# Linear attention stage: transposes ahead of a group's first scores, query product behind them, and VectorE's query and output work ahead of its masks

## The chip, the cores and the metric

One core of a Trainium2 chip runs the whole program. The metric is the time of the device in microseconds (us), the median of several executions. The engines are TensorE (PE, with its weight loads as PEld), VectorE (DVE), ScalarE (ACT), GpSimd (POOL) and SyncE (SP), which issues the copies by DMA.

## The reference

The input x is 32 sequences of 128 tokens with 128 features, and a context of the same shape goes with it. Four blocks follow each other, each added to x behind a gate: softmax attention, a mixture of experts, a causal linear attention, and an MLP with weights of +1 and -1. The change lies in the third block. What it computes is this (the features are split into 16 heads of 8):

```python
Q = (layernorm(x) @ Wq + bq); K = (ctx @ Wk + bk); V = (ctx @ Wv + bv)      # per head
q, k = elu(Q) + 1, elu(K) + 1
def step(carry, xs):                   # over the tokens
    Si, Zi = carry
    q, k, v = xs
    Si = Si + einsum('bhd,bhk->bhdk', k, v)
    Zi = Zi + k
    num = einsum('bhd,bhkd->bhk', q, Si)
    return (Si, Zi), num / (q * Zi + 1e-6)
x = x + tanh(g) * (V_lin @ Wo + bo)
```

## The kernel before, in words

The 32 sequences are worked in 8 groups of four. A tile of 128x512 floats holds one group. The linear attention is written without the recurrence: for each head the scores of all pairs of tokens are queries times values, what lies above the diagonal is set to zero, and the masked scores weigh the keys. Denominators are the query times the running sum of keys, by a product with a triangular matrix (`triT`).

The order is written out by hand, per engine, and the engines meet through semaphores. Each engine has a function `linear_group(n, g, u, t)`. In one call two groups are in work at once: group g is in its scores, and group n = g + 1 is being prepared. `attention_schedule` calls it with (n=0, g=None), (1, 0), then three trips of a loop with two calls each, (2, 1) to (7, 6), and at last (None, 7). A call with a group g has eight slots, p = 0 to 7. I call a call "the round of g".

What a slot does for group g: PE writes two score tiles of 128x512 into PSUM (`scores(p)`, L1254). DVE masks and evicts the even one in a single multiplication by `triT` (`weigh(p)`, L1127). ACT copies the odd one (L586), and POOL masks the copy (`mask_causal`, L653 and L655). Two slots later PE multiplies both with the keys (`weigh_keys`, L1632). The four PSUM tiles of the scores are used in a ring, so scores(p) waits until slot p-2 is evicted. POOL's queue in a round is: mask of slots 0, 1, 2, then `phi_q` (L778), mask 3, `xb_add` (L686, residual plus output bias of group g-1), mask 4, `phi_k` (L786), mask 5, `power` (L663, L665: the standard deviation's inverse and the shift of the layer norm), mask 6, mask 7.

What the slots carry besides, for group n: PE transposes the normalised tokens `xn` into M0 (`next_transposed`, L1235), which waits for ACT's `ln_norm` of the round before (L333). ACT copies them to `xnT` (`linear_t`, L491). PE multiplies by Wq1 (L1591) and the context by Wv1 (L1593). DVE takes the negative part of the queries (`queries_min`, L1135), ACT the positive part (`queries_max`, L569), then the upper halves of the values (`values_high`, L574). `q_hi` (ACT L539) and `queries_low` (DVE L1158) split the finished queries into two float16 parts. SP then copies them by DMA from `QS` to `Qst` (L303, through L253), and `scores(0)` of the next round waits for those copies. The layer norm of group n + 1 starts at slot 5: `ln_stats` on DVE (ends in L828), `power` on POOL, `ln_norm` on ACT as the last thing of slot 7 (L333 into `xn`).

For group g-1 the round does the end: DVE inverts the denominators (L1109, two halves), normalises (L1116), PE multiplies by Wo1 (`linear_out`, L1671), and DVE adds the result to X (`add_y4`, L1098). Key sums are PE L1605, read by DVE L1104 and L1106.

## Time and profile before

| | us |
|---|---|
| median of 3 runs (687.77 to 691.2) | 688.29 |
| profiled execution, its own time | 685.73 |
| its span, first to last instruction | 683.8 |
| of it the linear attention's rounds 0 to 6, first scores of group 0 to first scores of group 7 | 119.9 |
| round 7 and the first MLP product, up to 585.13 | 19.4 |

The 119.9 us are the stretch from 445.83 to 565.73. The mean granted TensorE clock of the execution was 0.934 of full speed. In the rows, times are starts in us from the start of the span, followed by a duration in us. A group of instructions that stands in one row has its first start and the time to its last end. Ends are modelled, so neighbouring rows of an engine can overlap by some 0.1 us, and the distance from start to start is the better measure.

### The profile page before, as it was taken

The numbers are of one execution on the slowest core, as the hardware profiler recorded it, in microseconds if no ns is written. First come the engines' busy times: TensorE is split into PE (matmuls) and PEld (weight loads), VectorE is DVE, ScalarE is ACT, GpSimd is POOL, SyncE is SP. The second block draws the span as 40 slices with busy tenths as digits, with TensorE's granted clock in tenths as the row PEclk, the third lists the DMA queues.
The fourth block names the chain that finished last, engine by engine and source line by source line (L and its number), as shares of the span: only waits on it lengthen the run. The fifth ranks groups of instructions, "written<-read, shape, count | busy, mean of one in ns | idle before, by whom it ended". The sixth has DMA issues, their size and how long they took to land. (4 is left out here: it accounts for less than half of the span.)

```text
span 683.8 us, 17400 instructions
## 1 busy us (share of the span) xinstructions
PE 561.7 (82%) x6074; PEld 314.9 (46%) x6090; DVE 520.1 (76%) x1220; ACT 403.0 (59%) x768; POOL 385.6 (56%) x541
## 2 busy tenths in 40 slices
PE   3578788888667799899899989577788886899996
PEld 1345565555544333434434323245555554455554
DVE  3577778767547689889889788469979998676754
ACT  3347768777575556656656544466656665365652
POOL 6445655656458477777777778357756676101000
PEclk9978999999666999999999999889988999899999
DMA  6382333311010000000000000233323330000001
GB/s 173 92 191 70 81 81 82 75 30 46 1 35 1 0 1 2 0 0 0 0 0 0 0 1 0 56 89 81 87 49 77 74 86 10 0 21 26 25 22 32
DMA packets 30153, 29.00 MB, mean 42 GB/s; under 512 B 4179, under 2 KB 26625, under 8 KB 30097
## 3 DMA queue, kind: packets, MB, share of 16 engines
q1 hardware_dynamic: 28256, 25.84, 15.2%
q0 software_dynamic: 976, 2.21, 1.4%
q8 instruction: 36, 0.59, 0.3%
q10 hardware_dynamic: 864, 0.20, 0.2%
q14 instruction: 21, 0.16, 0.1%
HBM read 9.10 MB, written 2.10 MB: 16 GB/s over the span
## 5 line engine op out<-in xcount | busy, mean ns | idle before, releaser
L742 POOL TENSOR_SCALAR_AFFINE_SELECT Eq<-Eq 128x512 f32<-128x512 f32 x128 | 78.6, 638 | 74.2 <-ACT Eq L437 74.1
L763 POOL TENSOR_TENSOR QS<-Eq,QS 128x512 f16<-128x512 f32 x64 | 72.9, 1158 | 39.3 <-ACT QS L499 39.1
L437 ACT ACTIVATE Eq<-PB 128x512 f32<-128x512 f32 x128 | 69.7, 601 | 32.9 <-PE PB L1348 32.6
L925 DVE TENSOR_REDUCE rowmax<-PA 128x4 f32<-128x512 f32 x86 | 57.1, 685 | 31.9 <-PE PA L1339 18.6
L763 POOL TENSOR_TENSOR KS<-Eq,KS 128x512 f16<-128x512 f32 x64 | 73.0, 1156 | 12.7 <-ACT KS L499 12.0
L663 POOL TENSOR_TENSOR rstd<-veps,halfneg 128x4 f32<-128x4 f32 x33 | 33.4, 1014 | 77.7 <-DVE veps L828 77.7
L499 ACT CAST QS<-Eq 128x512 f16<-128x512 f32 x64 | 38.7, 616 | 53.2 <-DVE Eq L1058 46.2
L333 ACT ACTIVATE xn<-X,shift,rstd 128x128 f32 (+1 forms) x132 | 54.1, 483 | 14.5 <-POOL shift L665 14.4
L1058 DVE TENSOR_TENSOR Eq<-XN2T,PB 128x512 f32<-128x512 f32 x80 | 53.6, 678 | 9.0 <-PE PB L1515 6.0
L1058 DVE TENSOR_TENSOR Eq<-XN2T,PA 128x512 f32<-128x512 f32 x80 | 53.6, 677 | 8.2 <-PE PA L1515 8.2
L1381 PE MATMUL PO<-Eq,Vpad 128*32 128x128 f32 x1024 | 48.0, 306 | 11.7 <-ACT Oraw L422 7.7
L499 ACT CAST KS<-Eq 128x512 f16<-128x512 f32 x64 | 39.1, 616 | 22.8 <-DVE Eq L1058 22.8
L1235 PE MATMUL M<-idf,xn 128*128 128x128 f32 x128 | 23.5, 315 | 17.1 <-ACT xn L333 17.0
L653 POOL TENSOR_TENSOR Eq<-Eq,triT 128x4 f32<-128x4 f32 x48 | 12.4, 258 | 43.7 <-ACT Eq L586 43.6
L925 DVE TENSOR_REDUCE rowmax<-PO 128x4 f32<-128x512 f32 x42 | 28.8, 685 | 10.6 <-PE PA L1339 10.6
L1381 PEld LDWEIGHTS PO<-Eq,Vpad 128*32 128x32 f32 x1024 | 25.8, 117 | 23.5 <-issue 5.5
L1632 PE MATMUL PO<-Eq,Vpad 128*32 128x128 f32 x768 | 33.5, 287 | 1.5 <-POOL Eq L655 1.2
L617 ACT ACTIVATE Kst<-PB 128x512 f16<-128x512 f32 x32 | 18.3, 596 | 26.0 <-PE PB L1691 24.5
L1331 PE MATMUL PA<-later_keys,later_rows 32*128 32x128 bf16 x344 | 27.9, 233 | 6.9 <-DVE rowmax L925 6.8
L1550 PE MATMUL PO<-Eq,We 128*128 128x512 f32 x64 | 33.3, 602 | 0.1
L655 POOL TENSOR_SCALAR_AFFINE_SELECT Eq<-Eq 128x508 f32<-128x508 f32 x48 | 31.7, 661 | 0.0
L1547 PE MATMUL PO<-QS,Qst 128*128 128x512 f16 x64 | 24.5, 383 | 7.5 <-POOL QS L763 6.8
(272 smaller groups left out, 1629.3 us busy)
## 6 DMA issues: line engine op xcount, KB each, us to landing
Qst<-QS SPq DMA_DIRECT2D x64, 128.0 KB, 2.7
Kst<-KS SPq DMA_DIRECT2D x64, 128.0 KB, 2.7
ctxg<-in_ctxT SPq DMA_DIRECT2D x17, 256.0 KB, 3.0
out_x<-X SPq DMA_DIRECT2D x8, 256.0 KB, 2.3
We<-in_We POOLq DMA_DIRECT2D x1, 1280.0 KB, 10.8
X<-in_x SPq DMA_DIRECT2D x1, 512.0 KB, 4.5
Qst<-mT SPq DMA_DIRECT2D x32, 8.0 KB
k<-in_k POOLq DMA_DIRECT2D x1, 256.0 KB, 4.3
```

The lines of the kernel that those rows point to most:

```text
L333: last = nc.scalar.activation(xn[:, b, :], src[:, b, :], ACT.Identity, bias=shift[:, b:b + 1], scale=rstd[:, b:b + 1])
L437: nc.scalar.activation(Eq[c % NE][:, :, :].rearrange("s q t -> s (q t)"), PB[c % 2][:, :], ACT.Exp)\
L499: nc.scalar.copy(xs_hi[e % SPAN], xs[e % 4]).then_inc(S["xs_high"], 1)
L655: return g_.affine_select(out=e[:, :, 0:T - 1], in_=e[:, :, 0:T - 1], compare_op=ALU.is_ge, fill=0.0, base=0, pattern=[[0, PLACES], [1, T ...
L663: g_.tensor_tensor(rstd[:, :], veps[:, :], halfneg[:, :], ALU.pow).then_inc(S["ln_pow"], 1)
L742: g_.affine_select(out=Eq[c % NE][:, :, :], in_=Eq[c % NE][:, :, :], compare_op=ALU.is_ge, fill=0.0, base=0, pattern=[[0, QUADS], [1, T]], ...
L763: g_.tensor_tensor(xs_lo[e % SPAN], xs[e % 4], xs_hi[e % SPAN], ALU.subtract).then_inc(S["xs_low"], 1)
L925: v.reduce_max(rowmax[:, b, i, :], PA[c % 3][:, :].rearrange("t (q s) -> t q s", q=QUADS), AX.X)\
L1058: v.tensor_tensor(xs[e % 4], group(XN2T, g, W), RING[e % 4][:, :], ALU.mult)\
L1381: last = mm(PO0[32 * q:32 * q + 32, cols_of(2 * (i // 3) + place)], Vpad[n % BUFS][:, b, PLACES * q + i, :], Eq[c % NE][:, q, :], start=i ...
L1550: mm(PO0[:, :], We[:, e, :], xs[e % 4], start=False, stop=e == E - 1).then_inc(S["xs_used"], 1)
L1632: last = mm(PO[ug][32 * q:32 * q + 32, cols_of(b)], Vpad[ug][:, b, 4 * q + i, :], E4[m % NE4][:, q, :], start=i == 0, stop=i == PLACES - 1 ...
```

## The change

Five things move inside a round of `linear_group`. Nothing is added or left out, and the MLP, the experts and the softmax attention keep their code.

- PE: `next_transposed` goes from behind scores(0) and weigh_keys to the front of slot 0. `queries_values` is split: the query product goes from slot 1 to the end of slot 0, the value product stays in slot 1.
- ACT: `linear_t` goes ahead of slot 0's copy, `queries_max` ahead of slot 1's copy. `values_high` stays behind that copy.
- DVE: `queries_min` goes ahead of weigh(1), `queries_low` ahead of weigh(4), `add_y4` ahead of weigh(6).

```diff
--- before.py
+++ after.py
@@ -578,6 +578,10 @@
                     nc.scalar.activation(zexp["q"], zmin["q"], ACT.Exp).then_inc(S["q3_exp"], 1)
 
                 for p in range(8):
+                    if p == 0 and n is not None and not known(n, 1):
+                        linear_t(n, n + 1)
+                    if p == 1 and n is not None:
+                        queries_max()
                     if g is not None:
                         c = 2 * p + 1
                         act.wait_ge(S["p4b_odd"], g * 8 + (p + 1))
@@ -589,10 +593,7 @@
                         if p == 4:
                             ln_norm(0, LN4, None, None)
                         continue
-                    if p == 0 and not known(n, 1):
-                        linear_t(n, n + 1)
                     if p == 1:
-                        queries_max()
                         values_high()
                     if p == 2:
                         queries_exp()
@@ -1159,10 +1160,14 @@
                      .then_inc(S["q3_lo"], 1)
 
                 for p in range(8):
+                    if p == 4 and n is not None:
+                        queries_low()
+                    if before and p == 6:
+                        add_y4(g - 1)
+                    if p == 1 and n is not None:
+                        queries_min()
                     if g is not None:
                         weigh(p)
-                    if p == 1 and n is not None:
-                        queries_min()
                     if p == 2 and n is not None:
                         values_low()
                     if p == 3 and n is not None:
@@ -1170,14 +1175,10 @@
                         keys_min()
                     if before and p < 2:
                         invert(u, 2 * p, 2 * p + 2)
-                    if p == 4 and n is not None:
-                        queries_low()
                     if before and p == 2:
                         normalise4(g - 1, u)
                     if p == 5 and n is not None:
                         ln_stats(n + 1, n + (LN3 + 1))
-                    if before and p == 6:
-                        add_y4(g - 1)
                     if p == 6 and n is not None:
                         denominators(n, u)
                     if n is None:
@@ -1582,13 +1583,15 @@
                 ug = 1 - u
                 jn = 1 if t is None else t + 2
                 jg = (1 if known(g, 1) else GROUPS // 2) if t is None else (t + 1 if u == 0 else t + 2)
-                def queries_values():
+                def queries():
                     pe.wait_ge(S["t3_ready"], n + 1)
                     if known(n, 1):
                         pe.wait_ge(S["x2_ready"], GROUPS)
                     else:
                         pe.wait_ge(S["k3_sum"], n)
                     mm(M1[:, :], Wq1[:, :], xnT[:, :], start=True, stop=True).then_inc(S["q3_ps"], 1)
+
+                def values():
                     pe.wait_ge(S[f"ctx1_in{u}"], jn * 16)
                     mm(M0[:, :], Wv1[:, :], ctxg[u][:, :], start=True, stop=True).then_inc(S["v3_ps"], 1)
 
@@ -1634,20 +1637,23 @@
                         last.then_inc(S["p4_pv"], 1)
 
                 if g is None:
-                    queries_values()
+                    queries()
+                    values()
                     keys()
                     key_sums()
                     return
                 for p in range(8):
+                    if p == 0 and n is not None:
+                        next_transposed()
                     scores(p)
                     if p >= PAIRS_BEHIND:
                         weigh_keys(g, ug, p - PAIRS_BEHIND)
                     elif not known(g, 1):
                         weigh_keys(g - 1, u, 8 + p - PAIRS_BEHIND)
                     if p == 0 and n is not None:
-                        next_transposed()
+                        queries()
                     if p == 1 and n is not None:
-                        queries_values()
+                        values()
                     if p == 2 and n is not None:
                         keys()
                     if p == 4 and not known(g, 1):
```

PE, start of a loop round (the unconditional branch of the loop is just ahead). L1254 are the scores, L1632 the weighing of the keys, L1235 the transposes of `xn`, L1591 the query product. Before:

```order
L1619 ISA
L1254 MATMUL PB<-Qst,Kst 128x128 x8
L1626 ISA
L1632 MATMUL PO<-Eq,Vpad 32x128 x8
L1610 REGISTER_ALU
L1611 REGISTER_ALU
L1235 MATMUL M<-idf,xn 128x128 x4
L1254 MATMUL PA<-Qst,Kst 128x128 x8
L1626 REGISTER_ALU
L1632 MATMUL PO<-Oraw,Vpad 32x128 x8
L1586 REGISTER_ALU
L1591 MATMUL M<-xnT,Wq 128x512
```

The same place of the changed kernel, whose lines have other numbers (L1236 transposes, L1255 scores, L1635 weighing, L1592 query product):

```order
L1614 REGISTER_ALU
L1236 MATMUL M<-idf,xn 128x128 x4
L1620 ISA
L1622 ISA
L1255 MATMUL PB<-Qst,Kst 128x128 x8
L1629 ISA
L1635 MATMUL PO<-Eq,Vpad 32x128 x8
L1587 REGISTER_ALU
L1592 MATMUL M<-xnT,Wq 128x512
L1255 MATMUL PA<-Qst,Kst 128x128 x8
L1629 REGISTER_ALU
L1635 MATMUL PO<-Oraw,Vpad 32x128 x8
```

The transposes now stand ahead of both score tiles of slot 0, and the query product ahead of slot 1's.

ACT, the same place. L586 (L590 in the changed kernel) copies an odd score tile, L491 copies the transposed tokens, L569 is `queries_max`, L574 `values_high`. Before, with the semaphores that each waits for:

```order
L585 ISA [waits p4b_odd]
L586 COPY Eq<-PB 128x512 [waits p4_pv]
L488 REGISTER_ALU
L490 REGISTER_ALU [waits t3_ps]
L491 COPY xnT<-M 128x512 [waits q3_ps]
L583 REGISTER_ALU
L585 REGISTER_ALU [waits p4b_odd]
L586 COPY Eq<-PA 128x512 [waits p4_pv]
L569 ACTIVATE XN2T<-M,cols 128x512 [waits q3_phi,q3_min]
L324 ISA [waits v3_ps]
L574 ACTIVATE KS<-M,cols 128x1024 [waits stacked0_quad2,stacked0_quad3,stacked0_quad1,stacked0_quad0]
```

The changed kernel:

```order
L490 REGISTER_ALU [waits t3_ps]
L491 COPY xnT<-M 128x512 [waits q3_ps]
L587 ISA
L589 ISA [waits p4b_odd]
L590 COPY Eq<-PB 128x512 [waits p4_pv]
L569 ACTIVATE XN2T<-M,cols 128x512 [waits q3_phi,q3_min]
L587 REGISTER_ALU
L589 REGISTER_ALU [waits p4b_odd]
L590 COPY Eq<-PA 128x512 [waits p4_pv]
L324 ISA [waits v3_ps]
L574 ACTIVATE KS<-M,cols 128x1024 [waits stacked0_quad2,stacked0_quad3,stacked0_quad1,stacked0_quad0]
```

The copy of slot 1 now stands between `queries_max` and `values_high`, where it stood ahead of both.

DVE, slots 0 and 1 of a round. L1127 (L1128) is weigh, L1109 (L1110) a half of the inversion, L1135 (L1136) `queries_min`. Before:

```order
L1127 TENSOR_TENSOR Eq<-PB,triT 128x512
L1109 RECIPROCAL den<-den 128x256
L1124 REGISTER_ALU
L1126 REGISTER_ALU
L1127 TENSOR_TENSOR Eq<-PA,triT 128x512
L1132 REGISTER_ALU
L1134 REGISTER_ALU
L1135 TENSOR_SCALAR XN2T<-M,cols 128x512
L1109 RECIPROCAL den<-den 128x256
```

The changed kernel:

```order
L1128 TENSOR_TENSOR Eq<-PB,triT 128x512
L1110 RECIPROCAL den<-den 128x256
L1133 REGISTER_ALU
L1135 REGISTER_ALU
L1136 TENSOR_SCALAR XN2T<-M,cols 128x512
L1125 REGISTER_ALU
L1127 REGISTER_ALU
L1128 TENSOR_TENSOR Eq<-PA,triT 128x512
L1110 RECIPROCAL den<-den 128x256
```

`queries_min` has changed places with slot 1's mask. The first half of the inversion is still ahead of both.

## Rows read from the trace of the kernel before

**Rows 1.** The page, busy time of each engine over the whole span

```profile
PE 561.7 (82%) x6074; PEld 314.9 (46%) x6090; DVE 520.1 (76%) x1220; ACT 403.0 (59%) x768; POOL 385.6 (56%) x541
```

**Rows 2.** Busy time by round; behind POOL the granted clock, DMA share, GB/s

```profile
445.83:462.10 16.27, 13.54 (x184) 8.04 (x185) 10.98 (x26) 10.65 (x21) 9.33 (x18) 0.85 0.35 84
...
479.12:496.97 17.85, 13.37 (x225) 8.77 (x225) 16.10 (x31) 11.84 (x25) 12.14 (x22) 1.00 0.32 77
496.97:515.23 18.26, 16.23 (x224) 10.40 (x225) 15.06 (x30) 10.16 (x20) 10.98 (x20) 0.82 0.30 72
...
549.39:565.73 16.34, 13.37 (x225) 8.77 (x225) 15.54 (x31) 11.24 (x24) 11.81 (x22) 1.00 0.28 65
```

**Rows 3.** PE in order of time, round 6 (start, us, instruction, idle before it)

```profile
549.39 0.40 PE L1254 MATMUL PB<-Qst,Kst 32*128 32x128 f16 x8 [1.06 <-DMA Qst<-QS]
...
550.29 0.66 PE L1235 MATMUL M<-idf,xn 128*128 128x128 f32 x4
...
551.78 1.12 PE L1591 MATMUL M<-xnT,Wq 128*128 128x512 f32 x2
...
562.65 1.16 PE L1605 MATMUL M<-triT,phiK 128*128 128x128 f32 x8 [0.81 <-POOL phiK L786]
...
564.06 0.65 PE L1632 MATMUL PO<-Eq,Vpad 128*32 128x128 f32 x16
565.73 0.40 PE L1254 MATMUL PB<-Qst,Kst 32*128 32x128 f16 x8 [1.02 <-DMA Qst<-QS]
```

**Rows 4.** DVE in order of time, round 6

```profile
549.91 0.69 DVE L1127 TENSOR_TENSOR Eq<-PB,triT 128x512 f32<-128x512 f32 x1 [0.30 <-PE PB L1254]
550.52 1.74 DVE L1109 RECIPROCAL On<-On 128x256 f32<-128x256 f32 x1
...
552.94 0.75 DVE L1135 TENSOR_SCALAR XN2T<-M,cols 128x512 f32<-128x512 f32 x1
...
559.55 1.17 DVE L1158 SCALAR_TENSOR_TENSOR QS<-phiQ,QS 128x512 f16<-128x512 f32 x1
...
562.69 0.15 DVE L828 TENSOR_TENSOR veps<-veps,mv 128x4 f32<-128x4 f32 x1
...
566.14 0.69 DVE L1127 TENSOR_TENSOR Eq<-PB,triT 128x512 f32<-128x512 f32 x1 [0.15 <-PE PB L1254]
```

**Rows 5.** SP, the copies of the queries of round 6

```profile
560.79 2.50 SPq L253 DMA_DIRECT2D Qst<-QS  x4
```

**Rows 6.** ACT in order of time, round 6

```profile
550.99 0.58 ACT L491 COPY xnT<-M 128x512 f32<-128x512 f32 x1 [0.49 <-PE M L1235]
551.47 0.59 ACT L586 COPY Eq<-PA 128x512 f32<-128x512 f32 x1
553.73 0.69 ACT L569 ACTIVATE XN2T<-M,cols 128x512 f32<-128x512 f32 x1 [1.67 <-DVE XN2T L1135]
...
564.75 1.65 ACT L333 ACTIVATE xn<-X,shift,rstd 128x128 f32 x4
```

**Rows 7.** POOL in order of time, round 6

```profile
558.72 1.45 POOL L686 TENSOR_TENSOR XB<-X,bo 128x512 f32<-128x512 f32 x1
...
561.33 1.26 POOL L786 TENSOR_TENSOR phiK<-XN2T 128x512 f32<-128x512 f32 x1
...
563.32 1.01 POOL L663 TENSOR_TENSOR rstd<-veps,halfneg 128x4 f32<-128x4 f32 x1
```

**Rows 8.** ACT, the layer norm at the end of rounds 0, 2 and 3

```profile
461.39 1.65 ACT L333 ACTIVATE xn<-X,shift,rstd 128x128 f32<-128x128 f32 x4
...
494.49 1.65 ACT L333 ACTIVATE xn<-X,shift,rstd 128x128 f32 x4
...
514.91 1.65 ACT L333 ACTIVATE xn<-X,shift,rstd 128x128 f32 x4
```

**Rows 9.** DVE, round 0, where POOL has no xb_add

```profile
456.46 0.69 DVE L1158 SCALAR_TENSOR_TENSOR QS<-phiQ,QS 128x512 f16<-128x512 f32 x1 [0.24 <-ACT QS L539]
```

**Rows 10.** PE, the first scores of round 3

```profile
496.97 0.40 PE L1254 MATMUL PB<-Qst,Kst 32*128 32x128 f16 x8 [2.53 <-DMA Qst<-QS]
```

## The prediction, made before the changed kernel was run

> **What bounds the kernel now.** I read three views, in this order. The page's first part [rows 1] names no single bound: PE is busy 82% of the span and DVE 76%. So I read the busy time round by round, from the start of one round's scores(0) to the next [rows 2]. The seven rounds take 119.9 us. Round 6, with the clock at full speed all through, takes 16.34 us. DVE is busy 15.5 to 16.1 us in such a round and PE 13.4. So in these rounds DVE has next to nothing left. The reader is to see as well that not every round is like this one: round 2 takes 17.85 us, and round 3 takes 18.26 at a mean granted clock of 0.82. Rounds 1 to 6 take 565.73 - 462.10 = 103.63 us, 5.6 more than six times 16.34. The third view is round 6 engine by engine, in order of time [rows 3 to 7]. Below, S0 is the start of a round's scores(0), and times are from there (S0 = 549.39).
>
> What starts a round now? PE waits 1.02 to 1.06 us for the DMA of the queries [rows 3]. Its chain is: `queries_low` ends on DVE at 559.55 + 1.17 = 560.72, the copies are issued over 2.5 us from 560.79 [rows 5], and scores(0) starts at 565.73, 5.0 us after the end of `queries_low`. DVE itself would be free for the next mask only 0.15 us before it gets it [rows 4]. So two loops are nearly tied: the copies, and DVE's own work. A faster DMA chain alone would give some 0.15 us a round.
>
> Where are the transposes? They need `xn`. ACT starts the last normalisation at 564.75 and ends it at 566.40 [rows 6]: 17.01 after S0, and 0.67 AFTER the next scores(0). The same transposes stand at S0 + 0.90 in the order of before [rows 3], so `xn` comes just in time for them there. This is what the change turns around.
>
> **The change part by part.**
>
> *Transposes ahead of scores(0).* The four take 0.59 from start to start of what follows (0.66 as a row) [rows 3]. Had `xn` been there, they would lie inside the 1.02 us wait for the copies, and cost nothing. But it isn't. The new order makes scores(0) wait for the end of `xn` (S0 + 17.01), about 0.08 until PE has it, and 0.59 of transposes: S0 + 17.68, where the old order has 16.34. As a first reading that is 1.34 us a round. Behind the waiting transposes stand scores(0), the last two weighings of the group before, and the query product, and DVE, ACT and POOL wait for these. The cover for this wait is what DVE has left over, 0.15 us; DVE stands idle for the rest.
>
> *Does the chain to `xn` become shorter?* It now starts at S0, so I follow it. weigh(0) starts at 0.52, the inversion at 1.13, and its 1.74 less the usual 0.08 of overlap puts what follows at 2.79. Before, weigh(1) stood there, and `queries_min` started at 552.94, or 3.55 [rows 4]. Now `queries_min` starts at 2.79. Its input is ready: transposes done at S0, xnT at about S0 + 0.69 (0.70 from the transposes' start to ACT's copy and 0.58 for the copy) [rows 3, 6], the query product at 0.90, and 1.16 later its result (552.94 - 551.78) [rows 3, 4], at 2.06. That gains 0.76. But ACT now has slot 1's copy between `queries_max` and `values_high`, 0.48 by start to start (551.47 - 550.99) [rows 6]; before, that copy was done at 551.47 + 0.59, long ahead of `queries_max`. So `values_high`, slot 2's copy, POOL's mask of it and `phi_q` all come 0.76 - 0.48 = 0.28 earlier. POOL has no gap from there to `power`, so `phi_k` comes 0.28 earlier as well, and with it the key sums, scores(7), ACT's last copy and `xn`: its end moves from 17.01 to 16.73. The next scores(0) is then at 16.73 + 0.08 + 0.59 = 17.4.
>
> *`queries_low` ahead of weigh(4).* It would start at about 9.45 instead of 10.16. That makes the copies earlier, at S0 + 15.7 to 16.1 in place of 16.34, which is worth nothing once scores(0) waits for `xn`. Its price is uncertain. In round 0, without `xb_add` on POOL, it took 0.69 [rows 9]. In round 6 it was issued while `xb_add` ran (558.72 to 560.17) and took 1.17, ending 0.55 after that one [rows 4, 7]. If it always ends 0.55 to 0.6 after `xb_add`, whose start also moves by 0.28 at most, then the earlier place gains nothing for it, and weigh(4), weigh(5) and `ln_stats` come behind it: the variance (562.84, S0 + 13.45) then comes at 13.8 to 13.95, while POOL wants it at 13.65. That gives back 0.1 to 0.35 of the 0.28. Upper end: 17.75 a round. Lower end: it runs free in 0.69, and the round is 17.4. I take 17.55.
> The Trainium skill (SBUF — State Buffer, section "Who interferes with whom") says that a VectorE instruction with two SBUF inputs and a GpSimd instruction that reads SBUF exclude each other, and that the one that starts first keeps the shared pair of ports to its end. By that rule the round is at the upper end, 17.75; with ports that never conflict it would be 17.4. The trace's 1.17 against 0.69 agrees with the rule.
>
> *`add_y4` ahead of weigh(6).* It lies inside DVE's work, its inputs (`linear_out`, `xb_add`) are done by then, and the sum of the two is the same: nothing. In round 7 it moves one mask by 0.6 us ahead of DVE's last stretch, whose sum stays: nothing.
>
> *Sum at full clock.* The first round: `xn` of round 0 ends at 461.39 + 1.65 = 463.04 [rows 8]; with -0.28 + 0.67, scores(0) of round 1 comes at 463.4, 1.3 later than 462.10. Five more rounds at 17.55 bring round 6 to 551.2 (549.39 now). Round 6 itself has no transposes behind it, as no group is prepared in round 7. DVE's own work then bounds it, 16.3 as before. Scores(0) of round 7 comes at 567.5 in place of 565.73: +1.8 us. That is less than six times 1.2, because the 5.6 us that rounds 1 to 6 lose now over 16.34 are not in it.
>
> *Of these 5.6, what stays?* Round 2's 17.85 is a late DMA: its `xn` was done at 494.49 + 1.65 = 496.14 [rows 8], 17.02 after S0, while scores(0) came at 496.97. In the new order that is covered, as the copies have over 1 us of room. Round 3 is the clock: PE idled 2.53 us ahead of it [rows 10], the granted clock then has a mean of 0.82, so part of the round ran at 1.2 GHz in place of 2.4, and the chain from S0 to the end of `xn` took 516.56 - 496.97 = 19.59 us, 2.6 more than in round 6 [rows 2, 8]. In the new order PE's last work of round 6 ends at about S0 + 15.0 (564.06 + 0.65 = 564.71, less 0.28) [rows 3], and the transposes start at 17.0: an idle stretch of 2.0 us at the end of every round. Rounds with 1.02 to 1.06 us there kept the full clock, the one with 2.53 lost it. The new stretch lies between. I take two to three rounds of the six with a low clock at their start, at half to all of round 3's 2.6 us, 1.3 each at the least: 3.5 us. Ends: none, and all six rounds at 1.6 (9.6).
>
> Together +1.8 + 3.5 = +5.3 us on the profiled execution's 685.73, 0.77%. The shown runs have a median of 688.29, 2.6 above it, so I add the same to that: 693.5.
>
> **Rivals.**
>
> *No change that can be told* (within 0.5%, 3.4 us, about what a measurement of this kernel can tell from none). The same late `xn`, but PE keeps its clock: +1.0 (17.4 a round) to +2.7 (17.75), so 689.3 to 691.0. For it: 1.06 us of idle ahead of round 6 cost no clock. Against it: 2.53 us did, and the new 2.0 are nearer to that. Chance 0.34.
>
> *Faster*, one mechanism: `xn` isn't late, since ACT or POOL get to the layer norm sooner than I follow. Then the transposes fill the wait for the copies, the query product is 0.6 us earlier and the round is bound by DVE alone, 15.85 to 16.34. Six rounds of 16.34 give -5.6 us, 682.7. It decides where `xn` ends before S0 + 15.7, 1.3 us sooner than in round 6. For it: the late copies of round 2 (its `xn` was 0.83 earlier than scores(0)). Against it: `xn` hangs on POOL's queue, which only moves by 0.28. Chance 0.10.
>
> *Much slower*: the clock falls in every round. +2.7 + 9.6 = +12 us, 700. Chance 0.14 for anything over 697.
>
> *My forecast*: late `xn`, part of the rounds with a low clock, 691.7 to 697. Chance 0.42.
>
> **How the numbers follow.** Slower by over 0.5% is my forecast and the much slower case: 0.56. Same: 0.34. Faster: 0.10. The predicted time is that of the likeliest case, 693.5. The range takes in the no-change case from its bottom, a little below 689, and the forecast with most of the much slower one: 687 to 699, leaving out the 0.10 of the faster case below and some 0.08 above.
>
> **What would show it.** In the profile after: (1) the transposes wait for ACT's `xn` in rounds 1 to 6, some 2 us each, and no PE wait for the copies is left. (2) ACT `queries_max` starts about 3.6 after S0 (before 4.34), and `values_high` 1.07 after it, with slot 1's copy between them. (3) A round with full clock takes 17.4 to 17.75. (4) DVE idles over 1 us ahead of weigh(0). (5) The granted clock from 463 to 567 is below that of before. (6) Outside the linear attention nothing moves. I am wrong if `xn` gets done by S0 + 16, or if the low clock stays away altogether.

## The result: slower by 12 us, more than forecast

| | before | changed |
|---|---|---|
| median, us (lowest to highest, runs) | 688.03 (685.43 to 691.2, 4) | 699.97 (699.6 to 700.31, 4) |
| ratio, 95% interval | | 1.0171 [1.0128, 1.0215] |
| profiled execution, us (span) | 685.73 (683.8) | 699.98 (698.1) |
| seven rounds, first scores(0) to eighth, us | 119.90 | 129.12 |
| mean granted clock over the span | 0.934 | 0.914 |

(Ratios are the comparisons' own with their intervals; they differ from the quotient of the medians beside them, mostly by some 0.2%, once by 0.5%.) The sign is as forecast; 693.5 was 6.5 us too low, and the time lies 1 us above the range's top.

The page's first part says as little as it did before [rows 1]; every share is within a point of what it was:

```profile
PE 574.2 (82%) x6090; PEld 318.7 (46%) x6090; DVE 526.0 (75%) x1220; ACT 405.1 (58%) x768; POOL 386.3 (55%) x541
```

Round by round, as in [rows 2] (length, then busy time of PE, PEld, DVE, ACT, POOL; granted clock, DMA share, GB/s):

```profile
450.49:468.22 17.73, 14.49 (x186) 8.29 (x186) 10.89 (x26) 11.60 (x23) 10.17 (x20) 0.79 0.32 76
468.22:487.06 18.84, 15.00 (x226) 9.28 (x226) 16.49 (x30) 11.81 (x23) 11.83 (x21) 0.91 0.31 71
487.06:504.60 17.54, 13.43 (x227) 8.72 (x226) 15.97 (x30) 11.51 (x23) 11.80 (x21) 1.00 0.32 77
504.60:524.15 19.55, 16.39 (x225) 10.07 (x225) 16.41 (x30) 11.61 (x23) 11.87 (x21) 0.79 0.28 67
524.15:544.26 20.11, 17.08 (x226) 10.43 (x226) 16.34 (x30) 11.71 (x23) 11.87 (x21) 0.75 0.28 65
544.26:562.60 18.34, 14.51 (x226) 9.26 (x226) 16.47 (x30) 11.80 (x23) 11.81 (x21) 0.93 0.30 71
562.60:579.61 17.01, 15.13 (x222) 9.19 (x222) 15.42 (x29) 10.61 (x21) 11.12 (x20) 0.84 0.27 62
```

Only round 2 has the full clock from end to end. It is 17.54 us long, and the forecast for such a round was 17.55. The others of rounds 1 to 5 are 0.8 to 2.6 us longer than it. PE in order of time shows both kinds, round 2 and what follows it:

```profile
486.45 0.66 PE L1236 MATMUL M<-idf,xn 128*128 128x128 f32 x4 [2.02 <-ACT xn L333]
487.06 0.40 PE L1255 MATMUL PB<-Qst,Kst 32*128 32x128 f16 x8
...
487.96 1.13 PE L1592 MATMUL M<-xnT,Wq 128*128 128x512 f32 x2
...
504.01 0.65 PE L1236 MATMUL M<-idf,xn 128*128 128x128 f32 x4 [2.02 <-ACT xn L333]
504.60 0.40 PE L1255 MATMUL PB<-Qst,Kst 32*128 32x128 f16 x8
```

```profile
505.49 1.85 PE L1592 MATMUL M<-xnT,Wq 128*128 128x512 f32 x2
...
508.82 1.28 PE L1596 MATMUL M<-ctxg,Wv 128*128 128x512 f32 x2
...
523.11 1.11 PE L1236 MATMUL M<-idf,xn 128*128 128x128 f32 x4 [1.31 <-ACT xn L333]
...
525.70 2.08 PE L1592 MATMUL M<-xnT,Wq 128*128 128x512 f32 x2
```

The 1.02 us waits for the copies of the queries [rows 3] are gone; in their place stands a wait of 2.02 us for `xn`. The query product takes 1.13 us at full clock, and 1.56 to 2.08 in the five other rounds from 1 to 6, which run it wholly or in part at the lower level (1.2 GHz in place of 2.4). Over the whole stage the wait for `xn` sums to 11.7 us in seven places. It is shorter, 1.31 us, ahead of round 4, where the clock is low already: the transposes behind it take 1.11 us in place of 0.65.

DVE, ACT and POOL of round 2, as [rows 4], [rows 6] and [rows 7]; S0 is now 487.06:

```profile
487.58 0.69 DVE L1128 TENSOR_TENSOR Eq<-PB,triT 128x512 f32<-128x512 f32 x1 [1.05 <-PE PB L1255]
...
489.84 0.65 DVE L1136 TENSOR_SCALAR XN2T<-M,cols 128x512 f32<-128x512 f32 x1
...
496.42 1.57 DVE L1159 SCALAR_TENSOR_TENSOR QS<-phiQ,QS 128x512 f16<-128x512 f32 x1
...
500.56 0.15 DVE L829 TENSOR_TENSOR veps<-veps,mv 128x4 f32<-128x4 f32 x1
```

```profile
490.53 0.69 ACT L569 ACTIVATE XN2T<-M,cols 128x512 f32<-128x512 f32 x1 [2.31 <-DVE XN2T L1136]
491.12 0.58 ACT L590 COPY Eq<-PA 128x512 f32<-128x512 f32 x1
491.58 1.13 ACT L574 ACTIVATE KS<-M,cols 128x1024 f16<-128x1024 f32 x1
...
502.23 1.65 ACT L333 ACTIVATE xn<-X,shift,rstd 128x128 f32 x4
```

```profile
496.01 1.44 POOL L687 TENSOR_TENSOR XB<-X,bo 128x512 f32<-128x512 f32 x1
...
500.79 1.02 POOL L664 TENSOR_TENSOR rstd<-veps,halfneg 128x4 f32<-128x4 f32 x1 [0.17 <-DVE veps L829]
```

`queries_min` starts at S0 + 2.78, slot 1's copy sits between `queries_max` and `values_high`, and `xn` is done at S0 + 16.82. The transposes start 0.13 later.

Of the span's +14.3 us, 10.4 lie between the first query product (433.26 before, 437.25 now) and the first product of the MLP (585.13 before, 599.52 now). The other 4.0 are older than the change's stage. 3.3 of them arise at the very start, where DVE's first operation behind the loads took 5.31 us, and 1.97 before:

```profile
10.14 5.31 DVE L850 TENSOR_SCALAR Wq<-Wq 128x128 f32<-128x128 f32 x1 [3.33 <-DMA cols<-in_bv]
```

```profile
10.07 5.30 POOL L676 MEMSET Vpad<- 128x2048 f32 x3
```

The load is not late: the operation starts at 10.10 in the kernel before. It ends at 15.45, just behind GpSimd's three memsets of 1.81 us each (to 15.37); before, it ended at 12.07, just behind the first of them. That is chance, not the change: it takes 5.2 to 5.7 us in eight of the sixteen profiles here, with either order, and 0.41 us in a second profile of the changed kernel.

### The profile page after: what moved, and what is told of

Same layout as the page of the kernel before. It is cut to its first block and busy times, and to the rows that moved or that the text cites. A ratio compares the mean times of both kernels' runs of the same rounds, so it can differ in the third digit from the quotient of the medians.

```text
span 698.1 us, 17416 instructions
## 1 busy us (share of the span) xinstructions
PE 574.2 (82%) x6090; PEld 318.7 (46%) x6090; DVE 526.0 (75%) x1220; ACT 405.1 (58%) x768; POOL 386.3 (55%) x541
## 5 line engine op out<-in xcount | busy, mean ns | idle before, releaser
L1382 PE MATMUL PO<-Eq,Vpad 128*32 128x128 f32 x1024 | 48.1, 306 | 11.8 <-ACT Oraw L422 7.7
L1236 PE MATMUL M<-idf,xn 128*128 128x128 f32 x128 | 24.4, 323 | 27.9 <-ACT xn L333 27.9
L1635 PE MATMUL PO<-Eq,Vpad 128*32 128x128 f32 x768 | 35.7, 311 | 0.8 <-DVE Eq L1128 0.8
L1236 PEld LDWEIGHTS M<-idf,xn 128*128 128x128 f32 x128 | 18.1, 166 | 33.6 <-issue 16.6
L1128 DVE TENSOR_TENSOR Eq<-PB,triT 128x512 f32<-128x512 f32 x32 | 21.7, 679 | 13.1 <-PE PB L1255 13.0
```

Of the source, the lines that this page charges most:

```text
L1236: last = nc.tensor.transpose(dst[:, b * T:(b + 1) * T], src[:, b, :], idf[:, :])
L1382: last = mm(PO0[32 * q:32 * q + 32, cols_of(2 * (i // 3) + place)], Vpad[n % BUFS][:, b, PLACES * q + i, :], Eq[c % NE][:, q, :], start=i ...
L1635: last = mm(PO[ug][32 * q:32 * q + 32, cols_of(b)], Vpad[ug][:, b, 4 * q + i, :], E4[m % NE4][:, q, :], start=i == 0, stop=i == PLACES - 1 ...
```

## The experiments

Fourteen runs follow, one of them the changed kernel a second time. The edits are shown cut. "Stage" is the time from the first query product to the first MLP product: 151.87 us before, 162.27 changed.

**VectorE's three moves alone** (the kernel before, with `queries_low`, `add_y4` and `queries_min` ahead of the masks):

```diff
                 for p in range(8):
+                    if p == 4 and n is not None:
+                        queries_low()
+                    if before and p == 6:
+                        add_y4(g - 1)
+                    if p == 1 and n is not None:
+                        queries_min()
                     if g is not None:
                         weigh(p)
-                    if p == 1 and n is not None:
-                        queries_min()
...
-                    if p == 4 and n is not None:
-                        queries_low()
...
-                    if before and p == 6:
-                        add_y4(g - 1)
```

> The kernel before with VectorE's three moves alone; PE and ACT keep their order. My theory (scores wait for the late xn behind the transposes) puts nothing here: within 2 us of before, 686 to 690, with scores(0) still waiting for the copies of the queries. The rival that the moves of queries_low and the layer norm's statistics carry the loss expects at least half of the 12 us, 694 or more.

Measured: 691.39 us (10 runs) beside 687.86 (13), ratio 1.0063 [1.0028, 1.0098]; stage 153.58 (in a profiled execution of 686.45, the fastest of the ten). So they cost by themselves, which was not expected. The trace shows a lock between VectorE and GpSimd, but not where I had looked for it. `queries_low` is free (0.68 us in every round); `keys_min`, one line ahead, has it:

```profile
525.26 1.29 DVE L1153 TENSOR_SCALAR XN2T<-ksum 128x512 f32<-128x512 f32 x1
```

```profile
525.00 1.27 POOL L686 TENSOR_TENSOR XB<-X,bo 128x512 f32<-128x512 f32 x1
```

```profile
525.37 2.05 PE L1671 MATMUL M<-Wo,On 128*128 128x128 f32 x8 [1.53 <-DVE ksum L1146]
```

PE's wait ahead of `linear_out` has grown from 0.93-1.03 us in the kernel before to 1.53-1.57. The lock isn't what makes it longer: `linear_out` waits for the biased keys `ksum` (L1146), which DVE works out ahead of `keys_min`. They are late because of `queries_min`. PE has kept its old order, so its input comes no sooner, and DVE waits 0.32 to 2.19 us for it in rounds 1 to 6; slot 1's mask, which stood ahead of that point, now comes behind it and pushes DVE's later work back by the mask's 0.6 us. In round 5:

```profile
536.39 0.75 DVE L1135 TENSOR_SCALAR XN2T<-M,cols 128x512 f32<-128x512 f32 x1 [0.53 <-PE M L1591]
```

In four of six rounds here `linear_out` then takes 2.05 us, in one 1.79 and in one 1.13; in the kernel before it took 1.13 in all six. Rounds 2 to 6 have a clock of 0.82 to 0.90, round 1 has 1.00. In the changed kernel, whose query product comes earlier, the wait ahead of `linear_out` is at most 1.07 us in rounds 1 to 6 of both profiles, and `linear_out` takes 1.13 us, so this loss belongs to the old order on PE and isn't a part of the 12 us.

**The early transposes alone** (PE's `next_transposed` ahead of scores(0), shown here, and ACT's `linear_t` ahead of slot 0's copy):

```diff
                 for p in range(8):
+                    if p == 0 and n is not None:
+                        next_transposed()
                     scores(p)
...
-                    if p == 0 and n is not None:
-                        next_transposed()
```

> The kernel before with one move: PE's transposes, and ACT's copy of them, ahead of slot 0; the query product stays in slot 1 beside the value product, VectorE keeps its order. My theory expects the whole loss or more, 698 to 703: xn is as late as before the move, a full-clock round takes 17.4 to 17.9 us, and the transposes wait 1.5 to 2 us for ACT in six rounds. The rival (VectorE's moves) expects 686 to 690.

Measured: 692.25 us (4, from 689.55 to 699.1), ratio 1.0111 [1.0033, 1.019]; stage 157.32 in a profiled execution of 689.81. That is less than the whole loss that was expected. Three of rounds 1 to 5 are below full clock. A full-clock round is 17.45 us, with the wait for `xn` in it:

```profile
478.94 0.66 PE L1235 MATMUL M<-idf,xn 128*128 128x128 f32 x4 [1.75 <-ACT xn L333]
479.53 0.40 PE L1254 MATMUL PB<-Qst,Kst 32*128 32x128 f16 x8
```

The full change's round is 17.54. So the late operand comes from the transposes' place alone, and the query product's place and VectorE's moves give nothing back at full clock. Why fewer rounds lost their clock than in the full change is open; this profile is one of the fast ones of its kernel.

**The changed kernel a second time**, for its spread and its start-up.

> The changed kernel once more, unaltered, beside these. Its four runs lay at 699.6 to 700.3, while the others differ by 5 us from run to run, and the trace shows the first load of biases 3.4 us later than in the kernel before. If that start is chance, some runs now come 3.4 us lower, at 696, and the linear attention's seven rounds take 127 to 130 us again whatever the start does. If it belongs to the kernel, all runs stay at 700.

Measured: 700.15 us (693.81 to 705.88, 4), ratio 1.0155 [1.0082, 1.0228]. This profile has the early start-up (first query product at 433.80) and is just as slow, 701.34: its stage is 166.9. So the late start-up isn't what makes the kernel slow. The seven rounds take 133.70 us, more than the 127 to 130 expected. Six of them are below full clock, and one of them reads:

```profile
542.36:562.80 20.44, 17.29 (x227) 10.63 (x226) 16.42 (x30) 11.71 (x23) 11.86 (x21) 0.75 0.27 64
```

**The value product back beside the query product** (the changed kernel, both behind scores(0)):

```diff
                     if p == 0 and n is not None:
                         queries()
-                    if p == 1 and n is not None:
                         values()
```

> The changed kernel with the value product back beside the query product, both at the end of slot 0. In the low-clock rounds of the changed kernel ACT waited 0.9 us for the value product that stands behind slot 1's scores and weighings. If that split is a part of the loss, the time falls by 1 to 3 us (four low-clock rounds of 0.5 to 0.9 each); full-clock rounds stay at 17.5, as the late xn sets them. If it is not, nothing moves, 698 to 701.

Measured: 701.96 us (4), ratio 1.0218 [1.0165, 1.0272], no faster than the changed kernel. Splitting the two isn't the cause.

**Filling the wait.** The changed kernel with eight fp16 products, results unused, ahead of the wait for `xn`:

```diff
                 def next_transposed():

+                    pe.wait_ge(S["p4_den"], n)
+                    for _ in range(8):
+                        mm(M0[:, :], idh[:, :], w1[:, 0, :], start=True, stop=True)
                     pe.wait_ge(S["normed"], n + (LN3 + 1))
-                    pe.wait_ge(S["p4_den"], n)
```

> The changed kernel with 8 matmuls of 128x512 in float16 on constants, between the wait for the denominators and the wait for xn, so that PE is busy while it would wait for xn. They lie in PSUM that the transposes overwrite. If my theory is whole, they keep the clock at full speed through the rounds and take back the part that was the clock's, 5 to 7 us: 693 to 695. If the low clock is a by-product that costs nothing, the time stays at 700; if they cost PE time of their own, it rises.

Measured: 696.71 us (4), ratio 1.0157 [1.0097, 1.0217]. Five rounds are 17.79 or 17.80 us at clock 1.00. But the fillers also run ahead of scores(0) of round 0, where the clock is low, and cost 2.5 us there, which puts the time above the 693 to 695 expected. The same on the kernel before, with four fillers:

```diff
                 for p in range(8):
+                    if p == 0 and n is not None:
+                        pe.wait_ge(S["p4_den"], n)
+                        for _ in range(4):
+                            mm(M0[:, :], idh[:, :], w1[:, 0, :], start=True, stop=True)
                     scores(p)
```

> The kernel before with 4 matmuls of 128x512 in float16 on constants ahead of each first scores, in the wait for the queries' copies. It tells what the clock costs the old order. If two or three rounds lose their clock by that wait, filled ones keep it: seven rounds in 115 to 117 us in place of 119.9, and 684 to 686 in all. If the clock falls for another reason, the time stays at 688.

Measured: 687.94 us (10) beside 686.85 (15), ratio 1.0019 [0.9985, 1.0052]; seven rounds 116.4, but 1.2 us more ahead of the first.

So both again with `if not known(g, 1)`, that is not in round 0:

> The changed kernel with eight filler products (128x128x128 fp16, into the bank of the transposes, their result is not used) ahead of the wait for xn, but not in round 0, where they had cost 2.5 us. If the late xn costs 1.1 to 1.2 us a round and the rest of the changed kernel's loss is its clock: clock 1.00 in rounds 1 to 6, rounds of 17.5 to 17.9 us, seven rounds of 122 to 125 us (129.1 and 133.7 without fillers), total 691 to 695 us, ratio to the kernel before 1.005 to 1.01. If the clock is no separate cost but a sign of the same wait (the rival): total within 1.5 us of the changed kernel's 700.

> The kernel before with four such fillers ahead of scores(0), but not in round 0. If the clock is a cost of its own: clock 1.00 in rounds 1 to 6 and rounds of 16.3 to 16.6 us there, seven rounds of 114.5 to 117, total 683.5 to 686.5, ratio 0.995 to 0.999, and the difference to the changed kernel with fillers is 7 to 9 us: the six late rounds. If the clock is a sign alone: 687 to 688, no difference to the kernel before.

Measured: changed 694.09 us (691.14 to 695.58, 6), ratio 1.0119 [1.007, 1.0167]; before 685.17 (12) beside 686.92 (17), ratio 0.9981 [0.9946, 1.0015]. For the changed kernel the clock is thus a cost of its own: by the medians 6 us of 700. This size is rougher than the fact. The two kernels ran in different sessions (the kernel before had 688.03, 686.85 and 686.92 in them), and the intervals of the ratios overlap; but seven of the changed kernel's eight runs lie above all six of the filled one, and the seven rounds fell from 129.12 and 133.70 us to 122.93. For the kernel before the gain is inside what can be measured. Two rounds of each, changed kernel first (the useless products are 512 columns wide, as PE's rows below them show):

```profile
484.51:502.31 17.80, 15.12 (x234) 9.50 (x234) 15.97 (x30) 11.50 (x23) 11.80 (x21) 1.00 0.32 76
502.31:520.10 17.79, 15.10 (x233) 9.49 (x232) 16.04 (x30) 11.50 (x23) 11.80 (x21) 1.00 0.30 74
```

```profile
501.33:517.76 16.43, 14.38 (x228) 9.08 (x229) 15.31 (x30) 10.94 (x23) 11.37 (x22) 1.00 0.35 87
517.76:534.18 16.42, 14.38 (x229) 9.08 (x229) 15.65 (x31) 11.35 (x24) 11.91 (x23) 1.00 0.32 76
```

```profile
517.83 1.90 PE L1616 MATMUL M<-w,idh 128*128 128x512 f16 x8 [0.58 <-DVE den L1105]
519.57 0.60 PE L1236 MATMUL M<-idf,xn 128*128 128x128 f32 x4
520.10 0.40 PE L1255 MATMUL PB<-Qst,Kst 32*128 32x128 f16 x8
...
521.00 1.13 PE L1592 MATMUL M<-xnT,Wq 128*128 128x512 f32 x2
```

The last row is the point: behind a filled wait the query product takes 1.13 us, in each of rounds 1 to 6.

**Curing the late `xn`: first try.** The layer norm of a group is moved one round earlier, its sums on VectorE to slot 7 (in the changed kernel, and in the one before; VectorE's part of the edit, GpSimd and ScalarE move as in the second try):

```diff
-                    if p == 5 and n is not None:
+                    if p == 5 and known(n, 1):
                         ln_stats(n + 1, n + (LN3 + 1))
+                    if p == 7 and n is not None:
+                        ln_stats(n + 2, n + (LN3 + 2))
```

> The changed kernel with the layer norm one round earlier: statistics of group n+2 at the end of slot 7, power at the start of the next round, ACT's normalisation in slot 1, so that xn lies ready some 12 us before the transposes want it (one more dummy group of statistics and normalisation is worked at the end). If the late xn is the cause, the transposes fill the wait for the copies and a round is bound by VectorE or the copies: 16.2 to 16.6 us, 680 to 685 in all, faster than both kernels. If the loss came from the low clock or the split of query and value product whatever xn does, it stays above 693.

> The kernel before (scores ahead of transposes) with the layer norm one round earlier, as in the changed kernel with the early norm. It tells whether the layer norm's late place costs the old order anything. My theory: in the old order xn comes just in time, so a full-clock round stays at 16.2 to 16.5 us and the whole at 684 to 689. If POOL's power and ACT's normalisation weigh on the old order too, it gets faster by 3 us or more; if VectorE's statistics in slot 7 delay weigh(0), it gets slower, as the early norm of the changed kernel showed (rounds of 16.7).

Measured: 693.29 us (4), ratio 1.0102 [1.0036, 1.0167], and 692.48 (6), ratio 1.0094 [1.0057, 1.0131]. No wait for `xn` is left in rounds 1 to 6 of the first, yet both are slower than the kernel before, and slower than expected. DVE shows why (first kernel): with nothing in slot 5 it idles for the key sums, and the sums of the norm then stand between the masks of slots 7 and 0, for which the weighings wait.

```profile
551.50 0.69 DVE L1111 TENSOR_TENSOR den<-phiQ,M 128x512 f32<-128x512 f32 x1 [0.74 <-PE M L1616]
...
553.47 0.86 DVE L828 BATCH_NORM_STATS2 stats<-X 128x6 f32 x4
```

**Second try: the sums stay in slot 5**, for the group after the next; GpSimd's power moves to slot 0 of the next round, ACT's `ln_norm` to slot 1. Four kernels: the order of before; the changed order on PE and ACT, with `queries_low` and `add_y4` at their old places (`queries_min` stays ahead of slot 1's mask); all of the change, with `xb_add` a slot later; and the last with PE's and ACT's order of before.

```diff
+                    if p == 1 and n is not None and not known(n, 1):
+                        ln_norm(n + 1, n + (LN3 + 1), "t3_ps", n + 1)
...
-                    if p == 5 and n is not None:
+                    if p == 5 and known(n, 1):
                         power(n + (LN3 + 1))
...
-                        ln_stats(n + 1, n + (LN3 + 1))
+                        if known(n, 1):
+                            ln_stats(n + 1, n + (LN3 + 1))
+                        else:
+                            ln_stats(n + 2, n + (LN3 + 2))
```

```diff
-                    if p == 3 and not known(g, 1) and g is not None:
+                    if p == 4 and not known(g, 1) and g is not None:
                         xb_add(bo1, g - 1, "x3_ready", "p4_xb")
```

> The kernel before with the layer norm of a group one round earlier (its sums of VectorE still in slot 5, its power on GpSimd in slot 0 of the next round, ln_norm on ScalarE in slot 1), VectorE's order of work otherwise unchanged. In the kernel before the transposes never waited for xn by more than the copies behind them, so the theory that the late xn costs the changed kernel (and nothing else) expects no gain here by more than 1 us, 686 to 691 us, seven rounds of 117 to 122 us, the spread by the clock. The rival (the late norm limits the kernel before too) expects a full-clock round of under 16.1 us and a gain of 2 to 4 us.

> The changed kernel's order on TensorE and ScalarE with the layer norm a round earlier (sums in slot 5), and with queries_low and add_y4 back in their places of before on VectorE. If the late xn is the root of both the 1.1 to 1.2 us a round and the fall of the clock: no wait of the transposes for xn, full-clock rounds of 16.2 to 16.5 us, seven rounds of 116 to 121, total 685 to 690. If instead the transposes ahead of the first scores lower the clock by themselves (the rival): xn wait gone, but four or more rounds below full clock, seven rounds above 124, total above 693.

> The changed kernel with all its moves, the layer norm a round earlier (sums in slot 5), and GpSimd's xb_add one slot later, behind phi_k, so that queries_low no longer lies across it. Theory: xn wait gone; queries_low takes 0.69 to 0.8 us in place of 1.57; full-clock round 15.6 to 16.0, which is the changed order's own gain of 0.3 to 0.5 a round once its operand is there; seven rounds of 110 to 117, total 680 to 686. Rival (the early query product and the moved VectorE work are worth nothing even then): the same as the kernel before, 685 to 690, round 16.2 to 16.4.

> TensorE's and ScalarE's order of before, VectorE's three moves, the layer norm a round earlier and xb_add a slot later. If the moves on VectorE give the gain, this equals the changed kernel with the same two mends within 1.5 us (680 to 686); if the query product's place and the early transposes give it, this stays at 685 to 690 with full-clock rounds of 16.1 to 16.3, and the other is 2 to 4 us faster.

| | median, us (runs) | ratio to before [95%] |
|---|---|---|
| order of before, early norm | 686.39 (10) | 0.9983 [0.9949, 1.0018] |
| changed order on PE and ACT, early norm | 683.01 (5) | 0.9913 [0.9882, 0.9943] |
| all of the change, early norm, late `xb_add` | 683.24 (10) | 0.9959 [0.9929, 0.9988] |
| VectorE's moves, early norm, late `xb_add` | 684.61 (7) | 0.9950 [0.9933, 0.9968] |

The kernel before was at 687.33 (22). The first row: `xn` limits nothing in the old order. The second is the decisive one. The changed order lost 12 us; with its operand there (and with `queries_low` and `add_y4` at their old places) it is 17 us faster than that and beats the kernel before, and its interval lies clear of the first row's. The transposes now fit into the wait for the copies, and rounds 1 to 6 have the full clock (the two rows of PE are the end of the second round shown):

```profile
516.98:532.89 15.91, 13.62 (x224) 8.69 (x225) 15.21 (x31) 11.47 (x24) 11.53 (x21) 1.00 0.34 76
532.89:549.07 16.18, 13.62 (x225) 8.69 (x226) 15.60 (x31) 11.88 (x24) 11.86 (x23) 1.00 0.36 88
```

```profile
547.88 0.63 PE L1247 MATMUL M<-idf,xn 128*128 128x128 f32 x4
549.07 0.40 PE L1266 MATMUL PB<-Qst,Kst 32*128 32x128 f16 x8 [0.55 <-DMA Qst<-QS]
```

That also disposes of the rival that transposes ahead of the scores lower the clock by themselves. In the third kernel the total is as expected but the rounds aren't: 16.1 to 16.5 us in rounds 1 to 5 where 15.6 to 16.0 were expected. `queries_low` is free now, and the lock has moved to the norm's `nmean` (0.23 us in the changed kernel), so the denominators, and the transposes that wait for them, come late:

```profile
542.65 0.69 DVE L1165 SCALAR_TENSOR_TENSOR QS<-phiQ,QS 128x512 f16<-128x512 f32 x1
...
545.77 1.12 DVE L834 TENSOR_SCALAR nmean<-mv 128x4 f32<-128x4 f32 x1
```

```profile
549.05 0.63 PE L1247 MATMUL M<-idf,xn 128*128 128x128 f32 x4 [0.96 <-DVE den L1111]
```

The fourth is 1.4 us behind the third by the medians, a little ahead by the ratios, and the intervals overlap: whether VectorE's moves or the early query product give the third its gain is not told apart. Its profile, of the slowest of its seven executions (689.7), has a clock below full in every round and, like the first experiment, waits of 1.46 to 1.57 us ahead of `linear_out`.

## Why the prediction was wrong, step by step

*What bounds a round, and the transposes ahead of scores(0): right.* [Rows 3] and [rows 6] had put `xn` 0.67 us behind the next scores(0), and the wait came where they said.

*The chain to `xn`: right.* `queries_min` at S0 + 2.78 (2.79 forecast), `queries_max` at 3.47, `values_high` 1.05 behind it, `xn` done at 16.82 (16.73 plus 0.1 to 0.35 forecast).

*`queries_low`: right in its end, high in its effect.* It took 1.57 us and ended 0.54 after `xb_add` (0.55 forecast from [rows 4, 7]). The Trainium skill (SBUF — State Buffer, section "Who interferes with whom") has the first of two such instructions keep the shared ports to its end; 0.69, 1.17 and 1.57 us for one instruction, by when it meets `xb_add`, agree. But the variance was done at S0 + 13.65 in place of 13.8 to 13.95, so only 0.08 us was given back.

*The other signs: right.* DVE idles 1.05 us ahead of weigh(0), no wait for the copies of the queries is left in rounds 1 to 6, and their granted clock is below that of before, 0.87 against 0.95. Outside the stage nothing moved but the start-up.

*The sum at full clock: right in the total, by two misses that cancel.* With the wait filled the seven rounds take 122.93 us; the fillers overrun by 17.79 - 17.54 = 0.25 in six of them, so 121.4 without, against 119.90 + 1.8 = 121.7 forecast. A full-clock round was right (17.54 for 17.55). The first round was 0.3 too short (18.13 - 0.25 = 17.88, at a low clock, for 17.57 forecast), and the last 0.5 too long (15.83 for the 16.3 that DVE was to bound). Left out of the total was that scores(0) of round 0 stands behind transposes too: PE waits 1.07 us for the first `xn` there, and the stage's first scores come 13.24 us after the query product (12.57 before), 0.7 more.

*The low clock: this is the step that failed.* "I take two to three rounds of the six with a low clock at their start ... 1.3 each at the least: 3.5 us." In its place the profiles show five rounds of the six, 1, 3, 4, 5 and 6, below full clock, and 129.12 - 121.4 = 7.7 us; in the second profile 133.70 - 121.4 = 12.3. The medians agree within their spread: 700 less 694.09, plus the overrun's 1.5, is 7.4. The reading behind the step had three points, waits of 1.02 to 1.06 us that kept the clock and one of 2.53 that lost it, and I put 2.0 in the middle of them although the text itself calls it nearer to 2.53. It left out a fourth, the 1.46 us ahead of round 2, which kept the clock too. The same step took each loss at half of round 3's; a round in fact lost 0.8 to 2.6, in the second profile up to 2.9.

```profile
479.12 0.40 PE L1254 MATMUL PB<-Qst,Kst 32*128 32x128 f16 x8 [1.46 <-DMA Qst<-QS]
```

And the step had the low clock at the start of a round only. It comes at the end as well, ahead of the wait: behind round 3's low start the changed kernel's key sums are slow again, and the clock stays low through the wait into round 4. The kernel before has this at the end of its round 3 too (1.16 us for the same product at full clock [rows 3]). The first row is the changed kernel's, the second that of the kernel before:

```profile
518.75 1.50 PE L1608 MATMUL M<-triT,phiK 128*128 128x128 f32 x8 [0.32 <-POOL phiK L787]
```

```profile
511.86 1.89 PE L1605 MATMUL M<-triT,phiK 128*128 128x128 f32 x8 [0.81 <-POOL phiK L786]
```

*The much slower rival*, "the clock falls in every round ... 700", is what happened, but for one round; it had 0.14. That its 700 is met to the decimal is in part luck: its terms were 2.7 and 9.6 us, and its rounds 17.75 at full clock, where the runs show 17.54 and 7.4 to 12.3 for the clock. The no-change rival, which needed the clock to hold, is the filled kernel: 694.09 less 1.5 is 692.6, above its 691.0, and 0.7 of that is round 0.

*Accounting for the medians.* With both clocks held the difference is 694.09 - 685.17 = 8.9 us, 1.5 of it overrun, which leaves 7.4 for the late operand and round 0. The clock costs the changed kernel 7.4 and the one before 686.92 - 685.17 = 1.8 (inside its interval), 5.6 more; the sum of 13.0 stands against 12 to 13 measured. That this closes to a microsecond is partly luck too: the medians come from different sessions, and their intervals are some 3 us to either side. What I can't say is which rounds fall: round 2 followed a wait of 2.02 us and kept its clock, rounds 1 and 3 followed waits of 1.91 and 2.02 and didn't, and in rounds 4 and 5 it was low before their wait began. That filling the wait cures it in all six is shown; a rule for when an idle stretch costs is not.

## What to carry to other kernels

Before an instruction is moved ahead on an in-order engine, follow the operand it waits for: here everything hung on `xn` being about 1 us too late, and the same move with the operand a round earlier is a gain. If a move makes a new idle stretch on TensorE, price it twice, once as the wait and once as the work behind it at half clock; where trace rows bracket the stretch, take the nearer one and not the middle. A lock between VectorE and GpSimd need not go away by moving one of the two; look which instruction stands beside the other now.

## What the runs showed of the hardware

- Short idle stretches cost more than their length. After waits of 1.9 to 2.0 us the query product took 1.83 to 2.03 us in four rounds out of six of the changed kernel's two profiles, and 1.13, as at full clock, in the other two. After waits of 1.46 to 1.57 us (the first experiment and the last row of the table) `linear_out` took 1.54 to 2.05 us in ten rounds of twelve, and 1.13 in two. After shorter waits it nearly always took 1.13, but not always: 1.95 after one of 1.25 and 1.71 after one of 1.35 us (the first try with the early norm). Useless products in the wait brought rounds 1 to 6 to clock 1.00 and the kernel some 6 us forward.
- The lock catches small instructions with one input as well: `nmean` on 128x4 elements took 1.12 us with the early norm and the late `xb_add` for 0.23 in the changed kernel, `keys_min` 1.29 with VectorE's moves alone for 0.54, each beside `xb_add` and ending up to 0.3 us behind it. The Trainium skill (SBUF — State Buffer, section "Who interferes with whom") counts such VectorE operations among those that can take both port pairs; these rows agree.
- VectorE's first operation behind the loads took 0.2 to 0.4 us in four profiles, 1.5 to 2.0 in four and 5.2 to 5.7 in eight, starting at 9.9 to 10.4 us in all of them. In the kernel before and the changed one its end was that of the first and of the third of GpSimd's memsets beside it. So two single profiles of one kernel can differ by some 3 us from their start alone.
